# Softplus's exponential as powers on GpSimd, gelu's table loaded first, and copies of Wi between the two parts of a bias split

## The diff under test

Softplus's exponential leaves ScalarE: VectorE writes -|g| (`gam_neg`), and GpSimd raises e to it in four parts of 8 columns, one behind `rs_l1` of groups 0, 1, 2 and 3; the logarithm waits for all four. ScalarE's first table is then gelu's, with no exp ahead of it. VectorE's second row split (bo, gamma, beta) is cut in two, and two copies of Wi are put between. TensorE's `l0_turn(0)` goes ahead of the rows and the residual of group 0, with one idle matmul fewer ahead of the second halves and one more behind them. The DMA of `rows_f` goes from GpSimd's queue to ScalarE's, behind the first part of `mats`. GpSimd's `blocks_zero`, two iotas and the store of `spare` go from the start to behind the last `rs_l1`.

```diff
--- before.py
+++ after.py
@@ -52,6 +52,7 @@
 
 UNITS = ((0, GH), (GH, 2), (GH + 2, 2))
 NU = len(UNITS)
+EXPS = 4
 HALF_EXP = -0.5
 EULER = 2.718281828459045
 
@@ -137,7 +138,7 @@
         cmask = sb("cmask", [P, NCOND, B])
         bmask = sb("bmask", [P, P])
         half_exp = sb("half_exp", [P, 16])
-        euler = sb("euler", [P, GH])
+        euler = sb("euler", [P, B])
         warm = sb("warm", [P, 16])
         warm_w = sb("warm_w", [P, FF], BF16)
 
@@ -146,7 +147,7 @@
         hy2 = sb("hy2", [P, B])
         st1 = sb("st1", [64, B])
         gam_raw = sb("gam_raw", [P, B])
-        gam_abs = sb("gam_abs", [P, B])
+        gam_neg = sb("gam_neg", [P, B])
         gam_exp = sb("gam_exp", [P, B])
         gam_log = sb("gam_log", [P, B])
         gam_m = sb("gam_m", [P, B])
@@ -383,6 +384,7 @@
         sty_mm = sem("sty_mm")
         sty_ev = sem("sty_ev")
         sty_act = sem("sty_act")
+        neg_ready = sem("neg_ready")
 
         pick_dve_low = sem("pick_dve_low")
         pick_act_low = sem("pick_act_low")
@@ -906,12 +908,13 @@
             idle(3, 2)
             l0_up_half(1, 0)
             style(4)
-            idle(3, 3)
+            idle(3, 2)
             l0_up_half(0, 1)
             l0_up_half(1, 1)
+            idle(3, 1)
+            l0_turn(0)
             l0_rows(0)
             l0_residual(0)
-            l0_turn(0)
             for g in range(NG):
 
                 if g + 1 < NG - 1:
@@ -1024,13 +1027,8 @@
                 act.wait_ge(const_dve, 1)
                 nc.scalar.activation(warm[:], half_exp[:], func)
 
-            def softplus():
-                act.wait_ge(sty_act, 2)
-                link(nc.scalar.activation(gam_abs[:], gam_raw[:], ACT.Abs))
-                nc.scalar.activation(gam_exp[:], gam_abs[:], ACT.Exp, scale=-1.0).then_inc(sty_act, 1)
-
             def softplus_log():
-                act.wait_ge(sty_act, 3)
+                act.wait_ge(sty_act, 2 + EXPS)
                 nc.scalar.activation(gam_log[:], gam_exp[:], ACT.Ln, bias=1.0).then_inc(sty_act, 1)
 
             def pick_half(g, js):
@@ -1158,13 +1156,12 @@
 
             act.dma_start(cols[:], in_cols).then_inc(ld_ids, 16)
             act.dma_start(mats[:, 0:MAT_STYLE], in_mats[:, 0:MAT_STYLE]).then_inc(ld_mats, 16)
+            act.dma_start(rows_f, in_rows[:, 0:R_B3]).then_inc(ld_rows, 16)
             act.dma_start(x_t[:, 0:T], in_x_t[:, 0:T]).then_inc(ld_xt[0], 16)
             act.dma_start(mats[:, MAT_STYLE:MAT_EARLY], in_mats[:, MAT_STYLE:MAT_EARLY]).then_inc(ld_mats_l1, 16)
             with act.register("act_expert") as reg:
-                table(ACT.Exp)
+                table(ACT.Gelu)
                 style()
-                softplus()
-                table(ACT.Gelu)
                 gelu0(0)
                 pick_wi(2)
                 gelu0(1)
@@ -1230,9 +1227,16 @@
 
             def split_rows(s):
 
+                split_first(s)
+                split_rest(s)
+
+            def split_first(s):
                 f, h = rows_l3[:] if s.start == R_B3 else rows_f[:, s], rows3[:, s]
                 link(V.tensor_copy(h, f))
                 link(V.scalar_tensor_tensor(f, h, col(C_M1, NB), f, ALU.mult, ALU.subtract))
+
+            def split_rest(s):
+                f, h = rows_l3[:] if s.start == R_B3 else rows_f[:, s], rows3[:, s]
                 link(V.tensor_copy(h, f))
                 link(V.scalar_tensor_tensor(f, h, col(C_M2, NB), f, ALU.mult, ALU.subtract))
                 V.tensor_copy(h, f).then_inc(rows_split, 1)
@@ -1280,10 +1284,11 @@
 
             def style():
                 dve.wait_ge(sty_act, 2)
+                V.scalar_tensor_tensor(gam_neg[:], gam_raw[:], -1.0, gam_raw[:], ALU.mult, ALU.min).then_inc(neg_ready, 1)
                 V.tensor_scalar(gam_m[:], gam_raw[:], 0.0, 1e-8, ALU.max, ALU.add)
 
             def style_log():
-                dve.wait_ge(sty_act, 4)
+                dve.wait_ge(sty_act, 3 + EXPS)
                 link(V.tensor_tensor(gam_s[:], gam_m[:], gam_log[:], ALU.add))
 
             def pick_half(g, h, js):
@@ -1689,9 +1694,10 @@
             tables()
             with dve.register("dve_expert") as reg:
                 pick_half(0, 0, (0, 1))
-                split_rows(slice(R_BO, R_B3))
+                split_first(slice(R_BO, R_B3))
                 pick_half(0, 1, (0, 1))
                 pick_half(1, 1, (0, 1))
+                split_rest(slice(R_BO, R_B3))
                 pick_wi(2)
                 pick_wi(RWI)
                 style()
@@ -1817,9 +1823,16 @@
                 pool.wait_ge(tvar_ready, q + 1)
                 inv_sqrt(tvar[:, i, :], trs[:, i, 0, :], trs[:, i, 1, :], 1.0 / S, 1e-8, trs_ready)
 
+            def exp_part(q):
+
+                if q == 0:
+                    pool.wait_ge(neg_ready, 1)
+                w = slice(B // EXPS * q, B // EXPS * (q + 1))
+                G.tensor_tensor(gam_exp[:, w], euler[:, w], gam_neg[:, w], ALU.pow).then_inc(sty_act, 1)
+
             def exp_dif(c):
                 pool.wait_ge(dif_ready, c + 1)
-                G.tensor_tensor(ratio[:], euler[:], dif[:], ALU.pow).then_inc(ratio_ready, 1)
+                G.tensor_tensor(ratio[:], euler[:, 0:GH], dif[:], ALU.pow).then_inc(ratio_ready, 1)
 
             def rs_l2(u):
                 pool.wait_ge(var2_ready, u + 1)
@@ -1864,18 +1877,11 @@
             def blocks_zero():
                 G.memset(bd_w, 0.0).then_inc(bd_zero, 1)
 
-            pool.dma_start(rows_f, in_rows[:, 0:R_B3]).then_inc(ld_rows, 16)
             pool.dma_start(ids_j[:], in_ids_j).then_inc(ld_idj, 16)
             G.iota(idx_i[:], pattern=[[1, E1]], base=0, channel_multiplier=0).then_inc(const_pool, 1)
             G.iota(pcol_i[:], pattern=[[1, 1]], base=1, channel_multiplier=1).then_inc(const_pool, 1)
             G.iota(iota_w[:], pattern=[[1, P]], base=1, channel_multiplier=0).then_inc(const_pool, 1)
-            G.iota(place[:].rearrange("p (q i) k -> p q i k", i=PG), pattern=[[2 * PT, GH // PG], [2, PG], [1, 2]], base=0,
-                   channel_multiplier=2 * PG).then_inc(const_pool, 1)
-            G.iota(spare[:], pattern=[[1, NT]], base=2 * T, channel_multiplier=NT).then_inc(const_pool, 1)
-            pool.wait_ge(const_pool, 5)
-            pool.dma_start(goals_by_slot, spare[:]).then_inc(st_spare, 16)
             pool.wait_ge(const_dve, 2)
-            blocks_zero()
             with pool.register("pool_expert") as reg:
                 pick_half(0, 0, (2, 3))
                 pick_half(1, 0, (2, 3))
@@ -1888,6 +1894,7 @@
                     if g + RWI + 1 < NG:
                         pick_wi(g + RWI + 1)
                     rs_l1(g)
+                    exp_part(g)
             rs_l0(4)
             rs_time(0)
             rs_time(1)
@@ -1899,6 +1906,12 @@
             rs_l1(5)
             rs_l1(6)
             rs_l1(7)
+            blocks_zero()
+            G.iota(place[:].rearrange("p (q i) k -> p q i k", i=PG), pattern=[[2 * PT, GH // PG], [2, PG], [1, 2]], base=0,
+                   channel_multiplier=2 * PG).then_inc(const_pool, 1)
+            G.iota(spare[:], pattern=[[1, NT]], base=2 * T, channel_multiplier=NT).then_inc(const_pool, 1)
+            pool.wait_ge(const_pool, 5)
+            pool.dma_start(goals_by_slot, spare[:]).then_inc(st_spare, 16)
             l2_gather(range(NG - 2))
             rs_time(2)
             rs_time(3)
```

## The computation

```python
# block 0: per sequence b one of 8 experts
h = gelu(x @ Wi[e0[b]] + bi[e0[b]])                  # 128 -> 512
x = layernorm(h @ Wo[e0[b]] + bo + x) * gamma0 + beta0
# block 1: style from a subject's embedding, then top-2 of 8 experts
h = layernorm(x) * ln_g + ln_b
h = (h - mean_t(h)) * rsqrt(var_t(h) + 1e-8)         # over the tokens of a sequence
sty = relu(relu(se @ hyp_w1 + b) @ hyp_w2 + b ... ) @ sty_w2 + b
gamma, beta = split(sty)                             # 128 x 32 each: feature x sequence
gamma = softplus(gamma) + 1e-8
h = h * gamma + beta
probs = softmax(h @ router_w); top 2; y = sum of 2 experts (128 -> 512 -> 128)
x = x + y
# block 2: adapter per sequence, layernorm; block 3: one of three branches per sequence, layernorm
```

## The kernel as it stood

| | |
|---|---|
| median of 3 runs | 160.72 us (159.98 to 166.13) |
| the profiled execution | 159.62 us, span 157.8 us |
| PE busy | 144.8 us, 92% of the span |
| PE weight loads | 111.5 us, 71% |
| DVE busy | 109.5 us, 69% |
| POOL busy | 80.5 us, 51% |
| ACT busy | 80.0 us, 51% |
| chain of waits, by engine | PE 75%, DVE 9%, ACT 5%, DMA 4%, issue 3%, POOL 1% |

### One profiled run, no edit

One profiled execution on the slowest core, in us unless ns is written; L12 is line 12 of the kernel. 1 busy time (PEld: TensorE's weight loads), 2 busy tenths in 40 slices (PEclk: granted clock), 3 DMA queues, 4 the chain that ended last, 5 costly groups with the idle time before them and its releaser, 6 DMA issues.

```text
span 157.8 us, 3745 instructions
## 1 busy us (share of the span) xinstructions
PE 144.8 (92%) x1226; PEld 111.5 (71%) x1231; DVE 109.5 (69%) x406; ACT 80.0 (51%) x217; POOL 80.5 (51%) x120
## 2 busy tenths in 40 slices
PE   6969999999988999999997999999999799999940
PEld 2324355446668999999993998999899546958830
DVE  2688857787899999889689498945034409278581
ACT  3033997768216374772761548554644354316500
POOL 6337135667434777494208777777776700024040
PEclk9999999999999999999999999999999999999997
DMA  4999997988999408996020267997211140000100
GB/s 114 349 403 387 387 308 246 293 276 251 360 414 407 190 4 278 378 376 190 0 71 0 50 163 215 315 312 236 69 53 33 37 144 6 0 0 6 66 33 33
DMA packets 13753, 29.41 MB, mean 186 GB/s; under 512 B 2322, under 2 KB 5034, under 8 KB 13734
## 3 DMA queue, kind: packets, MB, share of 16 engines
q1 hardware_dynamic: 11814, 26.62, 48.7%
q0 software_dynamic: 1344, 1.75, 3.7%
q10 hardware_dynamic: 576, 0.80, 1.7%
HBM read 26.67 MB, written 2.50 MB: 185 GB/s over the span
## 4 chain that ended last, share of the span: by engine, by line
PE 75%; DVE 9%; ACT 5%; DMA 4%; issue 3%; POOL 1%; DVEq 1%; POOLq 0%; ACTq 0%
PE ps L757 15%; PE ps L773 14%; PE ps L670 5%; PE ps L835 5%; PE ps L734 5%; PE ps L735 4%; PE ps L613 4%; DMA w_res<-in_rows_dram 4%; PE ps L874 3%; PE ps L867 3%; PE ps L646 2%; PE ps L596 2%; DVE oh L1488 1%; PE ps L816 1%; PE ps L657 1%
## 5 line engine op out<-in xcount | busy, mean ns | idle before, releaser
L1111 ACT ACTIVATE hid<-ps,w_res 128x128 f32<-128x128 f32 x92 | 26.2, 369 | 10.7 <-PE ps L757 10.7
L757 PE MATMUL ps<-x_slot,w_res 128*128 128x128 f32 x184 | 24.7, 277 | 1.1 <-ACT x_slot L1101 0.5
L1779 POOL TENSOR_SCALAR rs<-mv 128x1 f32<-128x1 f32 (+2 forms) x22 | 4.7, 211 | 40.1 <-DVE mv L1534 23.3
L773 PE MATMUL ps<-w_res,hid 128*128 128x128 f32 x184 | 24.4, 277 | 0.0
L757 PEld LDWEIGHTS ps<-x_slot,w_res 128*128 128x128 f32 x184 | 22.7, 191 | 2.4 <-ACT x_slot L1099 0.8
L773 PEld LDWEIGHTS ps<-w_res,hid 128*128 128x128 f32 x184 | 22.3, 192 | 0.4 <-issue 0.2
L1861 POOL DMA_INDIRECT y_back<-y_slot,goal x15 | 14.8, 985 | 4.8 <-issue 3.2
L874 PE MATMUL ps<-warm_w 128*128 128x512 bf16 x50 | 15.3, 429 | 2.0 <-DVE warm_w L1241 1.5
L1780 POOL TENSOR_TENSOR rs<-rs,half_exp 128x1 f32<-128x1 f32 (+2 forms) x22 | 15.2, 690 | 1.8
L734 PE MATMUL ps<-oh,hr_hi 128*128 128x512 f32 (+2 forms) x36 | 14.2, 401 | 1.0 <-DVE oh L1488 0.9
L1503 DVE TENSOR_TENSOR y_slot<-ps,w_res 128x128 f32<-128x128 f32 x23 | 6.6, 285 | 10.1 <-PE ps L773 10.1
(11 more groups left out here) (227 smaller groups left out, 302.8 us busy)
## 6 DMA issues: line engine op xcount, KB each, us to landing
w_res<-in_w_dram SPq DMA_DIRECT2D x15, 578.0 KB, 6.9
wo_ring<-in_wo_dram SPq DMA_DIRECT2D x32, 256.0 KB, 5.8
wi_ring<-in_w_dram SPq DMA_DIRECT2D x5, 578.0 KB, 6.6
wi_all<-in_wi_dram SPq DMA_DIRECT2D x4, 512.0 KB, 7.9
wi_all<-in_w_dram SPq DMA_DIRECT2D x2, 578.0 KB, 9.7
y_rows<-y_slot SPq DMA_DIRECT2D x3, 256.0 KB, 5.1
mats<-in_mats_dram SPq DMA_DIRECT2D x1, 576.0 KB, 13.1
y_tok<-y_back SPq DMA_DIRECT2D x2, 256.0 KB, 2.7
```

The lines of the kernel that those rows point to most:

```text
L757: mm = pe.matmul(up_place(f), w_up(n, f), x_slot[:, k % 2, a:a + P], start=True, stop=True)
L773: mm = pe.matmul(y_place(n), hid[:, n % RHID, f, :], w_down(n, f), start=f == 0, stop=f == NF - 1)
L1111: nc.scalar.activation(hid[:, n % RHID, f, :], up_place(f), ACT.Relu, bias=b_up(n, f)).then_inc((relu_low, relu_high)[f // FA], 1)
```

## On the chip

Slower: a run takes 3.0% more time than it did.

The kernel became slower: 165.18 us median of 4 runs (164.12 to 166.17), beside 159.98 and 160.72 us for the kernel before. The ratio to the kernel before is 1.030, 95% interval 1.016 to 1.044. Measured again on another occasion, both kernels on one chip, it took 165.08 us against 159.53, ratio 1.034 (1.031 to 1.037), which is clear of 2%.

What follows compares the result with a forecast made beforehand. Bound taken: the chain of waits before 48 us, through TensorE group by group, then the first half's routing. 6.6 - 0.9 (start) - 0.9 (idle) = 4.8, less 0.4 overlap: 4.4 on 160.2 gives 164.6 us, range 160.6 to 166.8.

Steps and rivals of the forecast that it cites:

- GpSimd's idle time of 0.97 us in each turn cannot take the powers: GpSimd's loop over groups: 0.97 us idle before 27.86 waits for VectorE's statistics, which wait for GpSimd's own earlier power.
- Rows buffers hang on the normalized groups, so TensorE stalls: TensorE, first stage: rows buffers wait for groups normalized in the lengthened loop, so TensorE stalls too; no size given.
- The powers lengthen the way to the last root over time: GpSimd up to the roots over time: four powers add 6.6 us, less 0.9 idle, less 0.4 for overlapping waits.
- The start comes 0.9 us earlier: ScalarE before the first gelu: without the table load gelu can follow its matmuls, ended at 16.02; 0.9 us to win.
- Everything behind the routing follows: From the first half's routing to the end: a shift there moves the end, 160.2 us plus 4.4 gives 164.6.
- The strongest way to the other side: GpSimd loop: VectorE and TensorE have slack, powers sink in, 0.9 us gain stays, 159.5 us; within 2% given 0.38.
- The moved constants cost nothing: GpSimd behind the last inverse root: the constants moved there fall into idle time and add 0 to the sum.

## Afterwards

### Why the prediction had the mechanism and missed a term

The main cause of the slowdown: four powers of 8 columns, 1.65 us each, were put on GpSimd into a loop that is serial over the groups (root of the variance on GpSimd, normalization on VectorE, root again on GpSimd), and the routing of the first half waits for the roots behind that loop (the roots over time: the same power for the statistics over time). A turn grew from 3.2 to 4.63 us, and the last root over time ended at 45.85 and, profiled again, 44.95 us in place of 41.05. A second cause came on top: behind the stalls that this brought, TensorE ran for some 3 us at half clock, which added 1.5 us. With the exponential alone put back on ScalarE and all other parts of the change kept, the kernel took 159.87 us, ratio to before 1.001 (0.999 to 1.003). With the powers alone added to the kernel before it took 166.12 us, ratio 1.043.

- *GpSimd's idle time of 0.97 us in each turn cannot take the powers, since it waits for what GpSimd's own root started.* Right. The idle time stayed at 0.85 us with the powers in. With each power cut to one column (0.55 us; 28 of the 32 columns are left out) the turn was 3.58 us and the kernel took 159.94 us; with all four powers ahead of the loop, where GpSimd had been idle, the turns were 3.19 us and the profiled execution took 161.19 us.
- *Rows buffers hang on the normalized groups, so TensorE stalls.* Right: stalls of 0.81 to 1.39 us ahead of the rows of groups 4 to 6, where there were none.
- *The powers lengthen the way to the last root over time by 6.6 us less the 0.9 of idle time they use, less 0.4 for overlap.* Right, and the overlap was smaller. From the start of the first inverse root to the end of the last root over time it took 18.89 us before and 24.44 in both profiles of the change: 5.55 us more, where 5.7 stood in the sum ahead of the 0.4. It was 18.89 us with the exponential back on ScalarE and 24.45 with the powers alone.
- *The start comes 0.9 us earlier.* Right at the gelu, and not measurable behind it. From ScalarE's reading of style's gamma, the last input of the softplus, to the first gelu it took 2.42 us before, 1.56 with the powers alone and 1.35 with the whole change. So the table gives 0.9 us and the other parts 0.2; the rest of the 1.4 us between 16.94 and 15.55 is that this execution was ahead by 0.3 already (14.20 for 14.52). The first inverse root began 0.75 us earlier in one profile of the change (21.41) and 1.65 in the other (20.51), so the start varies by as much as was to be won. That the last root came 4.8 and 3.9 us late, around the 4.4 that was taken, is in part luck: the overlap was over-allowed and the start fell to either side.
- *Everything behind the routing follows, so the time is 160.2 + 4.4 us.* This step failed. It took the matmuls behind the routing at their length of before, while it forecast in the same breath that TensorE would stall. In both profiled executions of the change the granted clock fell from 1.00 to 0.50 behind those stalls, from 48 to 51 and from 46.6 to 49.6 us. The last 32 down matmuls of block 0 took 1.94 us for 1.08, and with the routing and idle matmuls beside them that added 1.5 and 1.6 us between the last root and the first step behind the routing, the ranks of the tokens on VectorE (4.26 us before, 5.78 and 5.85 after). In four kernels made for the comparison that kept the clock at 1.00 there, it stayed at 4.26 or 4.27. Nothing in the sum stood for it. The first median, 165.18 us, is 0.6 us above the 164.6 forecast; measured on one chip against a steadier before, the change costs 165.08 - 159.53 = 5.5 us where 4.4 were forecast. The forecast time came nearer than the forecast change because its base, 160.2 us, lay above the 159.5 to 159.8 us that the kernel before took on the two chips; that is luck. With 13 more matmuls on a constant, most of them in the stalls, the profiled execution kept the clock at 1.00 and took 163.73 us, close to the sum without that term; over all its runs the gain was smaller (ratio 1.030 for 1.034, with overlapping intervals).
- *The strongest way to the other side: the parts sink into slack, 159.5 us.* It did not happen. Even powers of one column (0.55 us) did not sink in whole: the stretch to the last root was 20.09 us for 18.89, and that kernel came out near the one before (159.94 us, ratio 1.0035) with a start that was 1.7 us ahead in its profile.
- *The moved constants cost nothing.* Right: they stay moved in the kernel with the exponential put back, at ratio 1.001. The same number says that the new order of copies, splits and matmuls at the start brings nothing that can be measured either.

The Trainium skill, page "TensorE: Matmul & The Clock Gate", section "What's actually happening", says that the array's clock is gated to one of two levels by how busy TensorE has been recently. The traces agree: 1.00 and 0.50, and the fall came behind a stretch with waits at one group after another. The kernel with the added constant matmuls against the unaltered one (1.00 and 0.50 at the same time after the same start) fits that too.

The Trainium skill, page "ScalarE: Activation LUTs", section "What ACT_TABLE_LOAD costs", gives 1283 ns for a load and a drain of about 1380 ns more for each switch, 2.66 us in all. By that, as an estimate, the removed switch would have been worth up to 2.66 us of ScalarE. The trace of the kernel before has the 1.28 us and no such drain on either side of it:
```profile
15.28 0.23 ACT L1030 ACTIVATE gam_exp<-gam_abs 128x32 f32<-128x32 f32 x1
15.53 1.28 ACT L1025 ACT_TABLE_LOAD   x1
16.82 0.22 ACT L1025 ACTIVATE warm<-half_exp 128x16 f32<-128x16 f32 x1
16.94 0.58 ACT L1062 ACTIVATE h<-ps 128x512 f32<-128x512 f32 x1
```
From the load's start to the gelu's it is 1.41 us in all, so the measurement decides. Since the gelu's matmuls had ended at 16.02, no more than 0.9 us was to be had of it without the earlier copies.

### What to carry to other kernels

Idle time on an engine is only free if what ends it does not hang on that engine's own earlier work: trace the release back one turn before putting work in. Work added to a serial loop costs nearly its length times the turns (here 5.55 of 6.6 us), however small the engine's busy share. Ahead of the loop the same work put off the last root by about a quarter as much (1.35 us for 4.8), though over its runs that kernel still lost 1.9%. And where a change makes TensorE stall, add a term for its clock, or keep it busy with matmuls on a constant and look at the granted clock behind the stall: in a pair of profiles that gave back 1.6 us, over all runs less.

### What the runs showed of the hardware

- The length of GpSimd's power grows with the columns: from 0.55 us for 128x1, 1.1 us for 128x4 and from 1.64 us for 128x8, with e or a variance as the base.
- Stalls of TensorE of only 0.3 to 1.4 us each, between 27 and 47 us, were followed by some 3 us at half clock; where the halving fell differed between kernels (from 48 and 46.6 us in the change, from about 40 us with the powers alone), and with it what it cost.
- Two profiled executions of one unaltered kernel differ by 0.9 us in when the first group is ready (20.51 and 21.41 us), which is as much as the start of the change had to win.
- A table load on ScalarE took 1.28 us, and the next activation started 0.01 us behind it.
